# A recommendation tower: the pairwise products as one four-sample product with its diagonal blocks copied out, in place of one product per sample

## The chip, the cores and the metric

The kernel runs on one core of a Trainium2 chip. Its engines work side by side and are named as in the profile: PE (TensorE matmul) with PEld (its weight loads), DVE (VectorE), ACT (ScalarE), POOL (GpSimd, which here issues the gathers) and SP (SyncE, which here issues the plain transfers). The metric is device time in microseconds (us); lower is better. All times are medians of several executions unless one execution is named.

## The reference

For 512 samples the program looks up one row of 128 numbers in each of 26 tables, puts the sample's dense row of 128 numbers ahead of them, and forms all products between two of these 27 rows. These 351 products go with the dense row through a perceptron of three layers. All is float32.

```python
e = jnp.stack([tbl_0[ids[:, 0]], ..., tbl_25[ids[:, 25]]], axis=1)          # 512 x 26 x 128
combined = jnp.concatenate([dense[:, None, :], e], axis=1)                  # 512 x 27 x 128
interactions = jnp.einsum('bfd,bgd->bfg', combined, combined)               # 27 x 27 per sample
iu, ju = jnp.triu_indices(27, k=1)
z = jnp.concatenate([dense, interactions[:, iu, ju]], axis=1)               # 128 + 351
h = jnp.concatenate([z, dense], axis=1)                                     # 607
h = jnp.maximum(h @ W_top1 + b_top1, 0.0)                                   # 512 hidden
h = jnp.maximum(h @ W_top2 + b_top2, 0.0)                                   # 256 hidden
y = h @ W_top3
```

## The kernel before

The 512 samples are four tiles of 128 (TILES = 4, t = 0 to 3; LAST is 3). Within a tile a sample is numbered by q (0 to 31) and a slot j (0 to 3). `featT` holds everything transposed: partition = one of the 128 numbers of a row, and then [tile, q, slot, 32 columns], of which 27 are the sample's rows and 5 are padding.

Eight of the tables are looked up by one-hot matmuls (`lookup`, the first 48 us). The other 18 are gathered: POOL issues one indirect transfer for each table and tile, 72 in all, in the order of the tiles (L200), in five groups (g = 0 to 4) of four, four, four, four and two tables. For each group `turn_features(t, g)` has PE transpose the gathered rows into `tr_ps` and `store_features` has ACT copy them into `featT` (L210), which raises `tr_stored`.

A tile's work after that is, in this order:

- `gram_chunk(t, c)`, c = 0 to 3: eight values of q each. For each of the four samples of a q one matmul takes 27 columns of `featT` both as the loaded and as the moving operand and writes 27 x 27 products to the PSUM partitions 32 j to 32 j + 26 of `gram_ps` (L406). So a tile is 128 small matmuls, and the four samples of a q lie on four strips of 32 partitions.
- `arrange_pairs(t)` on DVE: it transposes the 32 x 32 blocks straight from `gram_ps` to `gramT` (L319, L335) and copies the diagonals that are needed into `pairs` (L332), in three parts.
- `turn_pairs(t)` on PE transposes the three parts into PSUM (L417), `pairs_turned(t)` on DVE copies them to `pairsT` (L343).
- `layer1(t)`: for each of four blocks of 128 hidden units one product with the dense rows (L421) and three with `pairsT` (L424); ACT applies bias and Relu (L225). Then `layer2` (L449, ACT L234) and `layer3` (L474, ACT L239).

Every engine runs its own instructions in the order in which they are written. That order is staggered by hand: while tile t's products are formed, layers of tile t - 1 and transposes for tile t + 1 stand between the chunks. The end of the program on PE is: `turn_features(3, 4)` (the last two gathers), `layer1(2)`, all chunks of tile 3, `layer2(2)`, the four dense products of tile 3, `turn_pairs(3)`, `layer3(2)`, and then the last tile's layers in a form that starts on the first third of `pairsT` (`layer1_last`, `layer2_last`), `layer3(3)`.

`gram_ps` is four banks of PSUM: [128, 2, 32, 32], a half for each parity of the tile. In the last tile free parts of it also hold results of layer 1 and turned pairs (`h1_block`, `pairs_block`). The row count of an instruction in the profile: each of these float32 products leaves two rows of PE and two of PEld, a transpose one of each.

## Time and profile before

| what | us |
|---|---|
| median of 3 runs | 124.23 |
| lowest and highest | 123.59, 126.49 |
| the profiled execution's own time | 126.49 |
| its span from first to last instruction | 124.5 |
| busy: PE, PEld | 95.5, 80.6 |
| busy: DVE, ACT, POOL | 46.8, 57.4, 75.4 |
| mean granted clock of TensorE, as a share of 2.4 GHz | 0.89 |

The profiled execution is the longest of the three: 2.0 us of its time lie outside its span, and it is 2.26 us above the median. Busy shares are averages over stages with different limits; what ends the program has to be read from the chain of waits and from the last 25 us.

### The profile page before, as it was taken

To read this page: it belongs to the slowest core of one execution; us is meant where nothing else is said; L and a number is where in the kernel's file an instruction comes from. 1 tells how busy PE (TensorE), PEld (TensorE's weight loads), DVE (VectorE), ACT (ScalarE), POOL (GpSimd) and SP (SyncE) were. 2 spreads that over 40 slices of the span, in tenths; PEclk is the share of its full clock that TensorE was granted. 3 is DMA by queue.
4 is the path that set the end of the run, shared out by engine and by line. 5 is a ranking of instruction groups with operands and counts; after the bars stand their busy time and mean duration, and the time that the engine had idled before them with its cause. 6 is when DMAs were issued, how large, how long until landed. Compare 5 with 4: busy or idle time off the path is not lost.

```text
span 124.5 us, 3369 instructions
## 1 busy us (share of the span) xinstructions
PE 95.5 (77%) x1476; PEld 80.6 (65%) x1476; DVE 46.8 (38%) x101; ACT 57.4 (46%) x91; POOL 75.4 (61%) x79
## 2 busy tenths in 40 slices
PE   5969789998599996349992393879519859939992
PEld 5946568885478884328791292669419549839890
DVE  3292979999766860004500061020430020016200
ACT  4066999999486938032037044203704332201233
POOL 3877987778887787777777777777777600000000
PEclk9999999999769999955899769999955877985999
DMA  1999999779999712222221122221212100000000
GB/s 54 248 253 297 271 226 243 211 196 251 239 295 232 213 49 58 53 61 54 61 51 54 51 55 55 55 55 53 58 45 61 47 21 0 5 5 0 0 0 1
DMA packets 5554, 13.20 MB, mean 106 GB/s; under 512 B 1862, under 2 KB 1862, under 8 KB 5540
## 3 DMA queue, kind: packets, MB, share of 16 engines
q1 hardware_dynamic: 3236, 8.27, 25.3%
q0 software_dynamic: 2304, 4.72, 14.9%
q8 instruction: 11, 0.18, 0.6%
q14 instruction: 3, 0.02, 0.1%
HBM read 12.98 MB, written 0.00 MB: 104 GB/s over the span
## 4 chain that ended last, share of the span: by engine, by line
POOL 56%; issue 19%; PE 16%; DMA 6%; POOLq 1%; ACT 1%; ACTq 0%
POOL rows L200 56%; DMA rows<-in_tbl,ids_sb 5%; PE mlp_ps L449 4%; PE mlp_ps L424 3%; PE gram_ps L406 2%; DMA ids_sb<-in_ids 1%; PE tr_ps L396 1%; PE tr_ps L424 1%; PE gram_ps L424 1%; PE mlp_ps L421 1%; POOLq L54 1%; PE mlp_ps L474 1%; PE gram_ps L421 0%; PE tr_ps L421 0%; ACT h2T L234 0%
## 5 line engine op out<-in xcount | busy, mean ns | idle before, releaser
L200 POOL DMA_INDIRECT rows<-in_tbl,ids_sb x72 | 74.6, 1036 | 22.8 <-issue 21.3
L210 ACT COPY featT<-tr_ps 128x512 f32<-128x512 f32 (+1 forms) x20 | 19.4, 982 | 21.1 <-PE tr_ps L396 21.0
L396 PE MATMUL tr_ps<-ident,rows 128*128 128x128 f32 x72 | 13.6, 316 | 17.6 <-DMA rows<-in_tbl,ids_sb 17.6
L360 DVE TENSOR_SCALAR onehot<-small_ids_sb,row_no 125x512 fp32r<-125x512 int32 x56 | 23.0, 482 | 3.5 <-DMA small_ids_sb<-in_small_ids 3.5
L396 PEld LDWEIGHTS tr_ps<-ident,rows 128*128 128x128 f32 x72 | 9.1, 155 | 21.1 <-DMA rows<-in_tbl,ids_sb 20.2
L488 PE MATMUL gram_ps<-onehot,table_hi 125*128 125x512 f32 x56 | 21.7, 404 | 1.2 <-ACT table_hi L248 1.2
L488 PE MATMUL gram_ps<-onehot,table_lo 125*128 125x512 f32 x56 | 21.4, 399 | 0.0
L319 DVE STREAM_TRANSPOSE gramT<-gram_ps 128x864 f32<-128x864 f32 x4 | 4.3, 1084 | 40.9 <-PE gram_ps L406 40.9
L406 PE MATMUL gram_ps<-featT 128*27 128x27 f32 x1024 | 13.9, 202 | 5.0 <-issue 4.6
L406 PEld LDWEIGHTS gram_ps<-featT 128*27 128x27 f32 x1024 | 11.9, 113 | 7.7 <-issue 6.1
L488 PEld LDWEIGHTS gram_ps<-onehot,table_hi 125*128 125x128 f32 x56 | 10.9, 195 | 3.7 <-ACT table_hi L248 1.3
L349 DVE TENSOR_TENSOR table_lo<-table_sb,table_hi 125x1024 fp32r<-125x1024 f32 x8 | 9.8, 1226 | 7.4 <-ACT table_hi L248 7.4
L488 PEld LDWEIGHTS gram_ps<-onehot,table_lo 125*128 125x128 f32 x56 | 10.9, 195 | 2.5
L225 ACT ACTIVATE h1T<-mlp_ps,par_sb 128x128 f32<-128x128 f32 x12 | 4.4, 368 | 16.8 <-PE mlp_ps L424 16.8
L248 ACT CAST table_hi<-table_sb 125x512 fp32r<-125x512 f32 x16 | 9.2, 626 | 6.2 <-DMA table_sb<-in_tbl 6.2
L449 PE MATMUL mlp_ps<-h1T,w_sb 128*128 128x128 f32 x64 | 11.8, 360 | 0.0
L449 PEld LDWEIGHTS mlp_ps<-h1T,w_sb 128*128 128x128 f32 x64 | 11.2, 271 | 0.2
L424 PE MATMUL mlp_ps<-pairsT,w1p_sb 117*128 117x128 f32 x72 | 10.9, 292 | 0.0
L270 ACT COPY featT<-gram_ps 128x512 f32<-128x512 f32 x8 | 8.5, 1068 | 3.7 <-PE gram_ps L488 3.7
L424 PEld LDWEIGHTS mlp_ps<-pairsT,w1p_sb 117*128 117x128 f32 x72 | 10.0, 210 | 0.0
L234 ACT ACTIVATE h2T<-mlp_ps,par_sb 128x128 f32<-128x128 f32 x8 | 2.8, 367 | 12.9 <-PE mlp_ps L449 12.9
L343 DVE COPY pairsT<-mlp_ps 117x128 f32<-117x128 f32 x10 | 2.4, 285 | 17.0 <-PE mlp_ps L417 15.1
(47 smaller groups left out, 76.4 us busy)
## 6 DMA issues: line engine op xcount, KB each, us to landing
table_sb<-in_tbl SPq DMA_DIRECT2D x8, 448.0 KB
small_ids_sb<-in_small_ids SPq DMA_DIRECT2D x8, 256.0 KB, 5.5
rows<-in_tbl,ids_sb POOLq DMA_INDIRECT x72, 3.2
w1p_sb<-in_w_pairs SPq DMA_DIRECT2D x1, 702.0 KB
w1d_sb<-in_w_dense SPq DMA_DIRECT2D x1, 512.0 KB, 7.8
w_sb<-in_w SPq DMA_DIRECT2D x1, 512.0 KB, 12.5
table_sb<-in_tbl SPq DMA_DIRECT2D x8, 52.0 KB
x_sb<-in_dense SPq DMA_DIRECT2D x1, 256.0 KB, 7.4
```

Source lines behind the costliest of these rows:

```text
L200: pool.indirect_dma_start(out=rows[:, t % 2, f, :], out_offset=None, in_=tables[f][:, :], in_offset=bass.IndirectOffsetOnAxis(ap=ids_sb[:, ...
L210: return copy(dst, src)
L225: nc.scalar.activation(h1T[:, t % 2, j, :], h1_block(t, j), ACT.Relu, bias=par_sb[:, j:j + 1]).then_inc(h1_ready, 1)
L248: nc.scalar.copy(table_hi[0:KR, i % 2, ks, :], table_sb[0:KR, i % RAW, ks, :]).then_inc(hi_ready, 1)
L270: nc.scalar.copy(dst, src).then_inc(lookup_stored, 1)
L349: nc.vector.tensor_tensor(table_lo[0:KR, i % 2, 0:LK[i], :], table_sb[0:KR, i % RAW, 0:LK[i], :], table_hi[0:KR, i % 2, 0:LK[i], :].bitcas ...
L360: nc.vector.tensor_scalar(onehot[0:KR, n % OH, :], small_ids_sb[0:KR, i % RAW, :], row_no[0:KR, kind, k:k + 1], None, ALU.is_equal).then_i ...
L396: last = nc.tensor.transpose(tr_ps[:, n % 2, i, :], rows[:, t % 2, f, :], ident[:, :])
L406: last = nc.tensor.matmul(gram_ps[SLOT * j:SLOT * j + F, t % 2, q, 0:F], one_sample, one_sample, start=True, stop=True)
L424: last = nc.tensor.matmul(h1_block(t, j), w1p_sb[0:KP, c, j * P:(j + 1) * P], pairsT[0:KP, t % 2, c, :], start=False, stop=(c == NKP - 1))
L449: last = nc.tensor.matmul(mlp_ps[:, j, 0:P], w2_sb[:, c, j * P:(j + 1) * P], h1T[:, t % 2, c, :], start=(c == 0), stop=(c == J1 - 1))
L488: return nc.tensor.matmul(out, part[0:KR, i % 2, k, :], rows_of_k[0:KR], start=start, stop=stop)
```

## The change

One matmul now handles the four samples of a q together. The loaded operand is all 128 columns of `featT[:, t, q]` (4 slots of 32, padding included) and the moving operand is 4 x 27 = 108 columns. The result is [128 partitions, 4 x 27]: the products of each of the four samples with each of the four. Only the four diagonal blocks (slot j against slot j) are wanted; the other twelve are computed and never read. `gram_ps` becomes [128, 2, 2, 512]: a chunk (two banks) for each parity of the chunk number m = 4 t + c, no longer of the tile. A new buffer `gram` in SBUF takes the diagonal blocks: for each chunk ACT copies the slots 0 and 1 and DVE the slots 2 and 3 (`store_diagonal`), each copy 32 partitions x 216 numbers, and `arrange_pairs` then reads `gram`. Chunk m may start when both engines have copied chunk m - 2. The padding of `featT` must now be zero, so the memset at the start writes that instead of PSUM.

```diff
+        gram = sb("gram", [P, 2, NQ, F])
-        gram_ps = psum("gram_ps", [P, 2, NQ, SLOT])
+        gram_ps = psum("gram_ps", [P, 2, 2, 512])
+        diag_act, diag_dve = sem("diag_act"), sem("diag_dve")
...
+        def store_diagonal(copy, t, c, s):
+
+            src = gram_ps[SLOT * s:SLOT * (s + 1), (t * NCH + c) % 2, :, 0:QB * NS * F]
+            src = src.rearrange("p b (q r g) -> p b q r g", q=QB, r=NS)[:, :, :, s, :]
+            dst = gram[SLOT * s:SLOT * (s + 1), t % 2, c * QC:(c + 1) * QC, :]
+            return copy(dst.rearrange("p (b q) g -> p b q g", q=QB), src)
...
+            def diagonals(t, c):
+                act.wait_ge(gram_done, t * NCH + c + 1)
+                if c == 0 and t >= 2:
+                    act.wait_ge(gramT_ready, 2 * (t - 1))
+                for s in (0, 1):
+                    last = store_diagonal(nc.scalar.copy, t, c, s)
+                last.then_inc(diag_act, 1)
...
             for t in range(TILES):
+                for c in range(NCH - 1):
+                    diagonals(t, c)
                 if 1 <= t < LAST:
                     hidden1(t - 1)
                 for g in turns_in(t, 0):
                     features(t + 1, g)
+                diagonals(t, NCH - 1)
...
+            def diagonals(t, c):
+                dve.wait_ge(gram_done, t * NCH + c + 1)
+                for s in (2, 3):
+                    last = store_diagonal(nc.vector.tensor_copy, t, c, s)
+                last.then_inc(diag_dve, 1)
+
             def arrange_pairs(t):
-                dve.wait_ge(gram_done, NCH * (t + 1))
-                src = gram_ps[:, t % 2, :, :].rearrange("p q g -> p g q")
-                nc.vector.transpose(gramT[:, t % 2, 0:F, :], src[:, 0:F, :]).then_inc(gramT_ready, 1)
+                dve.wait_ge(diag_dve, NCH * (t + 1))
+                dve.wait_ge(diag_act, NCH * (t + 1))
+                src = gram[:, t % 2, :, :].rearrange("p q g -> p g q")
+                nc.vector.transpose(gramT[:, t % 2, 0:F, :], src).then_inc(gramT_ready, 1)
...
-            nc.vector.memset(gram_ps[:, :, NQ // 2:NQ, :], 0.0).then_inc(pad_zero, 1)
+            nc.vector.memset(featT[:, :, :, :, F:SLOT], 0.0).then_inc(pad_zero, 1)
...
             for t in range(TILES):
-                if 1 <= t < LAST:
-                    pairs_turned(t - 1)
+                for c in range(NCH):
+                    diagonals(t, c)
+                    if 1 <= t < LAST and c == 1:
+                        pairs_turned(t - 1)
                 arrange_pairs(t)
...
             def gram_chunk(t, c):
-                if t >= 2 and c == 0:
-                    pe.wait_ge(gramT_ready, 2 * (t - 1))
+                m = t * NCH + c
+                if m >= 2:
+                    pe.wait_ge(diag_act, m - 1)
+                    pe.wait_ge(diag_dve, m - 1)
                 for i in range(QC):
                     q = c * QC + i
-                    for j in range(NS):
-                        one_sample = featT[:, t, q, j, 0:F]
-                        last = nc.tensor.matmul(gram_ps[SLOT * j:SLOT * j + F, t % 2, q, 0:F], one_sample, one_sample,
-                                                start=True, stop=True)
+                    four = featT[:, t, q, :, :]
+                    dst = gram_ps[:, m % 2, i // QB, (i % QB) * NS * F:(i % QB + 1) * NS * F]
+                    last = nc.tensor.matmul(dst.rearrange("p (s f) -> p s f", s=NS),
+                                            four.rearrange("d s f -> d (s f)"), four[:, :, 0:F],
+                                            start=True, stop=True)
                 last.then_inc(gram_done, 1)
...
                 if t == LAST:
 
-                    pe.wait_ge(gramT_ready, 2 * LAST)
+                    pe.wait_ge(diag_act, NCH * TILES - 1)
+                    pe.wait_ge(diag_dve, NCH * TILES - 1)
                     for j in range(J1):
                         layer1_dense(LAST, j)
```

The rest of the diff renames the places in `gram_ps` where the lookups, the last tile's layer 1 and its turned pairs are put (the same banks as before).

PE at the last tile, from the last two transposes of gathered rows to the turned pairs. Before (names in brackets are the semaphores waited on):

```order
L396 MATMUL tr_ps<-ident,rows 128x128 [waits tr_stored,rows_in_3_4]
...
L424 MATMUL mlp_ps<-pairsT,w1p_sb 128x128 x3
L406 MATMUL gram_ps<-featT 27x27 [waits gramT_ready,tr_stored]
L406 MATMUL gram_ps<-featT 27x27 x127
L449 MATMUL mlp_ps<-h1T,w_sb 128x128 [waits h1_ready]
...
L421 MATMUL gram_ps<-xT,w1x 128x128 x2
L417 MATMUL mlp_ps<-ident,pairs 117x128 [waits pairs_ready,h2_ready]
```

With the change:

```order
L421 MATMUL tr_ps<-ident,rows 128x128 [waits tr_stored,rows_in_3_4]
...
L452 MATMUL mlp_ps<-pairsT,w1p_sb 128x128 x3
L433 MATMUL gram_ps<-featT 128x108 [waits diag_dve,diag_act,tr_stored]
L433 MATMUL gram_ps<-featT 128x108 x7
L433 MATMUL gram_ps<-featT 128x108 [waits diag_dve,diag_act]
L433 MATMUL gram_ps<-featT 128x108 x7
L433 MATMUL gram_ps<-featT 128x108 [waits diag_dve,diag_act]
L433 MATMUL gram_ps<-featT 128x108 x7
...
L477 MATMUL mlp_ps<-h1T,w_sb 128x128 [waits h1_ready]
...
L445 MATMUL mlp_ps<-ident,pairs 117x128 [waits pairs_ready,h2_ready]
```

Nothing else moved on PE there: 128 matmuls became 32, and each chunk of 8 now waits for two copies two chunks back.

DVE at the last tile. Before:

```order
L343 COPY pairsT<-mlp_ps 117x128 [waits pairsT_done] x2
L319 STREAM_TRANSPOSE gramT<-gram_ps 128x864 [waits gram_done]
L332 COPY pairs<-gramT 128x117 [waits pairsT_done,gramT_ready]
L335 STREAM_TRANSPOSE gramT<-gram_ps 128x416
L332 COPY pairs<-gramT 128x117 [waits gramT_ready] x2
L343 COPY pairsT<-mlp_ps 117x128 [waits pairsT_done,h1_done]
```

With the change:

```order
L215 COPY gram<-gram_ps 32x216 [waits gram_done]
L215 COPY gram<-gram_ps 32x216
...
L342 STREAM_TRANSPOSE gramT<-gram 128x864 [waits diag_act,diag_dve]
L355 COPY pairs<-gramT 128x117 [waits pairsT_done,gramT_ready]
L358 STREAM_TRANSPOSE gramT<-gram 128x416
L355 COPY pairs<-gramT 128x117 [waits gramT_ready] x2
L366 COPY pairsT<-mlp_ps 117x128 [waits pairsT_done,h1_done]
```

Eight copies (two for each chunk) stand ahead of the transpose, which now waits for the copies of both engines; ACT has eight more likewise, ahead of the Relus of `layer2(2)`.

## Rows read from the trace of the kernel before

**Rows 1.** The page: PE busy time, and the chain that ended last by line.

```profile
PE 95.5 (77%) x1476; PEld 80.6 (65%) x1476; DVE 46.8 (38%) x101; ACT 57.4 (46%) x91; POOL 75.4 (61%) x79
...
POOL rows L200 56%; DMA rows<-in_tbl,ids_sb 5%; PE mlp_ps L449 4%; PE mlp_ps L424 3%; PE gram_ps L406 2%; DMA ids_sb<-in_ids 1%; PE tr_ps L396 1%; PE tr_ps L424 1%; PE gram_ps L424 1%; PE mlp_ps L421 1%; POOLq L54 1%; PE mlp_ps L474 1%; PE gram_ps L421 0%; PE tr_ps L421 0%; ACT h2T L234 0%
```

**Rows 2.** Timeline: start us, duration, engine, line; idle before it and its releaser.

```profile
93.02 1.12 PE L396 MATMUL tr_ps<-ident,rows 128*128 128x128 f32 x4 [4.00 <-DMA rows<-in_tbl,ids_sb]
...
97.98 0.94 POOL L200 DMA_INDIRECT rows<-in_tbl,ids_sb  x1 [0.30 <-issue]
...
101.30 0.69 PE L396 MATMUL tr_ps<-ident,rows 128*128 128x128 f32 x2 [1.54 <-DMA rows<-in_tbl,ids_sb]
```

**Rows 3.** Timeline of PE in the last tile: layer 1, the products, layers 2 and 1.

```profile
104.84 0.39 PE L421 MATMUL mlp_ps<-xT,w1x 128*128 128x128 f32 x2
...
105.74 0.39 PE L421 MATMUL mlp_ps<-xT,w1x 128*128 128x128 f32 x2
...
106.72 1.99 PE L406 MATMUL gram_ps<-featT 128*27 128x27 f32 x208
110.88 0.66 PE L406 MATMUL gram_ps<-featT 128*27 128x27 f32 x48 [2.17 <-issue]
...
111.48 3.57 PE L449 MATMUL mlp_ps<-h1T,w_sb 128*128 128x128 f32 x16
...
116.73 0.71 PE L424 MATMUL tr_ps<-pairsT,w1p_sb 117*128 117x128 f32 x4
```

**Rows 4.** Windows, PE alone: length, busy time (rows), granted clock, DMA share, GB/s.

```profile
101.30:104.60 3.30, 3.30 (x16) 0.52 0.00 0
...
111.48:114.70 3.22, 3.22 (x19) 0.50 0.02 5
```

**Rows 5.** Weight loads by tile: duration ns min/median/max, first and last start.

```profile
L406 PEld LDWEIGHTS gram_ps<-featT x1024: 101/105/145, 48.6 to 111.3; 128*27 128x27 f32 x171
...
L421 PEld LDWEIGHTS gram_ps<-xT,w1x x4: 192/192/192, 115.2 to 115.6; 128*128 128x128 f32 x4
```

**Rows 6.** Timeline of DVE after the last tile's products.

```profile
111.58 1.08 DVE L319 STREAM_TRANSPOSE gramT<-gram_ps 128x864 f32<-128x864 f32 x1 [11.03 <-PE gram_ps L406]
112.70 0.35 DVE L332 COPY pairs<-gramT 128x117 f32<-128x117 f32 x1
...
113.61 0.61 DVE L332 COPY pairs<-gramT 128x117 f32<-128x117 f32 x2
116.16 0.29 DVE L343 COPY pairsT<-mlp_ps 117x128 f32<-117x128 f32 x1 [1.93 <-PE gram_ps L417]
```

**Rows 7.** Groups by form: ACT copies out of PSUM, count, busy us, mean ns.

```profile
L225 ACT ACTIVATE h1T<-mlp_ps,par_sb 128x128 f32<-128x128 f32 x12 | 4.4, 368 | 16.8 <-PE mlp_ps L424 16.8
...
L284 ACT COPY xT<-tr_ps 128x512 f32<-128x512 f32 x1 | 0.6, 647 | 0.0
```

**Rows 8.** DMA queue of instructions; windows up to two stalls: all engines, clock, DMA.

```profile
q8 instruction: 11, 0.18, 0.6%
...
0.00:50.65 50.65, 43.43 (x338) 35.28 (x338) 33.77 (x69) 36.79 (x51) 38.69 (x41) 0.97 0.79 206
...
0.00:108.75 108.75, 84.12 (x1353) 70.43 (x1353) 43.56 (x93) 54.14 (x81) 75.38 (x79) 0.89 0.47 121
```

**Rows 9.** Timeline: gathers on POOL beside DVE instructions, early and later.

```profile
11.95 1.23 DVE L349 TENSOR_TENSOR table_lo<-table_sb,table_hi 125x1024 fp32r<-125x1024 f32 x1 [2.29 <-ACT table_hi L248]
...
12.13 1.96 POOL L200 DMA_INDIRECT rows<-in_tbl,ids_sb  x1 [0.30 <-issue]
...
59.24 0.95 POOL L200 DMA_INDIRECT rows<-in_tbl,ids_sb  x1 [0.30 <-issue]
...
59.64 0.61 DVE L332 COPY pairs<-gramT 128x117 f32<-128x117 f32 x2
```

**Rows 10.** Timeline of DVE at the start.

```profile
1.08 0.91 DVE L365 MEMSET gram_ps<- 128x1024 f32 x1 [0.21 <-issue]
...
5.53 1.01 DVE L360 TENSOR_SCALAR onehot<-small_ids_sb,row_no 125x512 fp32r<-125x512 int32 x2 [3.46 <-DMA small_ids_sb<-in_small_ids]
```

15 lines of the change are left out of this document (6 added, 9 removed).

## The prediction

> **What bounds the kernel now.** I read the page first, then the chain of waits, then the timeline of the last 25 us. PE has the most busy time, but more than half of the chain that ended last is POOL issuing gathers [rows 1], and that part has no matmul in it: POOL starts the last of 72 gathers at 97.98, and PE turns its rows at 101.30, after 1.54 us of idle time spent waiting for them [rows 2]. Whatever PE gains or loses earlier is absorbed as long as it is back at that wait in time. From 101.30 to the end PE is the chain: layer 1 of tile 2, the products of tile 3 from 106.72 to 111.48, layer 2 of tile 2, then tile 3's own layers from 116.73 [rows 3]. So the change is worth what it does between 106.72 and 116.73, plus anything it does to POOL. Two things in that stretch are not work: PE sits for 2.17 us in the middle of the products with nothing to wait for ("issue"), and the granted clock is 0.52 of 2.4 GHz from 101.30 to 104.60 and 0.50, the 1.2 GHz level, from 111.48 to 114.70, right behind that pause [rows 3, 4].
>
> **The products of tile 3.** Before: 4.76 us (106.72 to 111.48), of which 2.17 are the pause, so 2.6 us of work for 128 samples [rows 3]. After: 32 matmuls, two rows of PE each, so 64 rows of 108 moving columns against 128 loaded columns. No row has that shape. The nearest are the float32 products of layer 1, 128 against 128: eight rows from 104.84 to 105.74, 0.1125 us each at the full clock [rows 3]. That is the upper bound, 64 x 0.1125 = 7.2 us. If the moving columns alone set the pace, it is 108/128 of that, 6.1 us. Which it is, the loads tell: 105 ns for 27 columns and 192 ns for 128 [rows 5], 0.86 ns for each further column, so 128 columns occupy the load path for about 0.11 us, as long as the whole row of layer 1 takes. The loaded operand keeps its 128 columns here, and I take 7.2 us.
>
> **The pause.** It stands in a stretch in which PE eats over 400 instructions in 2 us. A stall at 50.65 comes after 676 rows of PE and PEld, this one at 108.75 after 2706, and the instruction queue moved 11 packets, 0.18 MB, for 2952 rows, 268 rows each [rows 1, 8]: the two lie 2030 rows apart, about eight packets of the same place in a packet. I read it as PE out of instructions until the next packet is in. With the change the products are 128 rows (PE and PEld) in 7.2 us instead of 512 in 2.6, and the pause goes. So the products go from 4.76 to 7.2 us, +2.4 us (+1.3 by the lower bound). They end, call it E, at 113.9 instead of 111.48.
>
> The Trainium skill speaks against this reading: "Runtime: NRT & Kernel Launch", section "Instruction fetch mechanics", has the fetch of the next page hidden as a rule, since the sequencer dispatches more slowly than pages fill. By that rule the pause is something else and could stay; that rival is priced below from the row. The trace shows a pause there, so at least here something is not hidden.
>
> **From E to the last tile's layer 1.** Before, `layer1_last` starts 5.25 us behind the products (111.48 to 116.73) [rows 3]. What PE does in it at the full clock: 16 rows of layer 2 (1.8 us) and eight dense ones (0.9), at 0.1125 each. In the profile the former take 3.4 us, since the clock is at 0.50 [rows 4]; without a pause there is nothing for the clock to fall on, and 1.6 us come back. But then DVE is late. Its copies and transposes: a DVE copy of 128 numbers out of PSUM takes 0.29 and a transpose of 864 takes 1.08 [rows 6], 1.07 ns per number, so 216 take 0.38 and two in a row about 0.7. On ACT 128 take 368 ns and 512 take 647 [rows 7], 0.73 ns per number, 0.43 for one and 0.8 for two. The two engines work side by side, each has a whole chunk (1.8 us) for 0.8 us of copies, and chunks alternate between two halves, so for all but the last chunk that is hidden, on ACT beside Relus that are done by then. The last one is in the open: the transpose starts at E + 0.9 instead of E + 0.1. From its start to the end of the last third of `pairs` it is 2.64 us (111.58 to 114.22) [rows 6], so that is at E + 3.5, while PE stood ready at E + 2.7. DVE's copies to `pairsT` stand behind it in its queue; from the first of them to `layer1_last` it was 0.57 us (116.16 to 116.73) [rows 3, 6]. So `layer1_last` starts at E + 4.2 with the last turn: 1.05 us less than the 5.25 of the profile, and 0.55 more than a run in which the clock did not fall (5.25 - 1.6 = 3.65). From there to the end nothing changes.
>
> **Sum.** Against the profiled execution of 126.49: +2.4 - 1.05 = +1.4 us. Against an execution without the fall of the clock: +2.4 + 0.55 = +3.0 us.
>
> **What is hidden.** Tiles 0 to 2: the products of each cost up to 7.2 - 2.6 = 4.6 us more of PE. For tile 2, the tightest, PE has 4.00 us idle before 93.02 and 1.54 before 101.30 [rows 2], together 5.5: cover enough, and if it were gone, each further microsecond would be one at the end. In tile 1 a chunk waits for DVE copies that stand behind the transposes of tile 0; that is some tenths, inside the same cover. The memset of 2,560 instead of 1,024 numbers takes 0.91 x 2.5 = 2.3 us; DVE then sat idle for 3.46 us before its first one-hot [rows 10], which hides the 1.4 more. The waits of the dense products for copies of chunk 14 are met long before.
>
> **Where the median stands.** The profiled execution is 2.26 us above the median. The two stretches at the low clock cost about 1.5 and 1.6 us in it (3.3 us of length at 0.52, and the 1.6 above); a run without either would be near 123.4, and the lowest was 123.59. So the median run has lost only part of this, and I take the middle between +1.4 and +3.0: 124.23 + 2.2 = **126.4 us**, 1.8% longer. Two per cent (2.5 us, 126.7) is about what a measurement of this kernel can tell from no change.
>
> **Rivals.**
> - The moving columns set the pace (the loads of 128 columns fit beside): 1.1 us less for the products. For it: a row of 128 x 128 is explained as well by 128 moving columns as by 128 loaded ones; against it: the load rows. It gives 124.23 + 0.3 to 1.9, so 124.5 to 126.1. Chance 0.21.
> - The pause stays. Price 2.17 us, decided by whether it hangs on the instructions passed or on something else in the products; 127.8 to 129.4. Against it: the place in the packets. Chance 0.06.
> - **Slower, by DVE in the way of the gathers.** A gather beside DVE's subtraction of two SBUF tensors took 1.96 us instead of 0.94, while the one at 59.24, beside copies to `pairs` from SBUF to SBUF, took 0.95 [rows 9]. The transposes now read SBUF. If that holds POOL up, each of the six in tiles 0 to 2 costs up to 1.0 us on the chain of gathers, which nothing hides; from the third held gather on it is over 2% by itself. At half of them, 126.4 + 3 = 129.4. The trace shows no transpose out of SBUF; the copies to `pairs` are the nearest row with one SBUF input, and they speak against it. Chance 0.07.
> - The clock: PE is busier before 101.30 and is not throttled at 101.30, which gives back the 1.5 us of the first low stretch; 124.9. Against it: PE waits for the last gathers as before. Chance 0.06.
>
> The Trainium skill, "SBUF — State Buffer", section "Who interferes with whom", says that a DVE instruction with at most one SBUF input outside the two-port modes does not contend with GpSimd. By that rule the third rival is void and the sum stands at 126.4; the gather of 0.95 beside copies with one SBUF input agrees [rows 9].
>
> **How the numbers follow.** The forecast has the remaining 0.60 and its own range is 125.6 to 127.2. The range to hold eight times in ten takes in the pace rival and the clock, and the spread of the runs: 124.7 to 128.2; it leaves out most of the second and third rivals. Over 126.7 lie four tenths of the forecast's share and those two, 0.38 in all; under 121.8 nothing but an unforeseen gain, 0.04; the rest is within 2%.
>
> **What the profile after would show.** 64 rows of products in tile 3 at 0.11 us each, without a gap in "issue"; a full clock from the products to the end; the transpose of the last tile some 0.9 us behind them, with ACT's copy as its releaser; PE waiting for DVE before the turned pairs, which it did not before; gathers 1.25 us apart and the last rows turned at about 101.3. A pace of 0.095, a gap of 2 us in the products, or gathers above 0.95 beside the transposes would each prove a step wrong.

## The result and the profile after

| what | before | after |
|---|---|---|
| median, us (runs) | 124.23 (6) | 130.12 (6) |
| lowest and highest | 123.59, 126.49 | 128.57, 134.64 |
| ratio of the times, 95% interval | | 1.0449 [1.038, 1.052] |
| span of the profiled execution | 124.5 | 128.3 |

The change makes the kernel slower by 4.5% by the ratio, some 5.6 us; the medians lie 5.9 us apart. The forecast was 126.4, its range ended at 128.2: both are missed. A ratio leaves out runs more than 1.5% above the fastest of their kernel, a median takes all of them, so the two can differ by a per cent.

The page of the changed kernel: busy times, the instruction queue, and the chain that ended last (the rows of [rows 1, 8]).

```profile
PE 107.6 (84%) x708; PEld 94.6 (74%) x708; DVE 65.3 (51%) x133; ACT 68.2 (53%) x123; POOL 77.1 (60%) x79
...
q8 instruction: 5, 0.08, 0.3%
...
POOL rows L198 58%; PE gram_ps L433 6%; PE mlp_ps L452 2%; DMA rows<-in_tbl,ids_sb 2%; PE tr_ps L452 2%; PE gram_ps L452 2%; DVE gramT L342 1%; DMA ids_sb<-in_ids 1%; PE mlp_ps L477 1%; POOLq L54 1%; PE mlp_ps L502 1%; DVE gramT L358 1%; PE mlp_ps L449 1%; DVE gram L215 1%; DVE pairs L355 1%
```

PE has fewer than half the instructions and 12 us more work. The chain is as before: gathers, then PE, but DVE now stands in it with its transposes and copies, which it did not before.

The timeline of PE in the last tile of the changed kernel (start, duration, what; idle before it and its releaser), against [rows 2, 3]:

```profile
102.32 0.44 PE L421 MATMUL tr_ps<-ident,rows 128*128 128x128 f32 x2 [0.72 <-DMA rows<-in_tbl,ids_sb]
...
106.17 7.29 PE L433 MATMUL gram_ps<-featT 128*128 128x108 f32 x64
113.30 1.97 PE L477 MATMUL mlp_ps<-h1T,w_sb 128*128 128x128 f32 x16
...
116.75 0.34 PE L445 MATMUL mlp_ps<-ident,pairs 128*117 128x128 f32 x1 [0.60 <-DVE pairs L355]
117.94 0.62 PE L445 MATMUL gram_ps<-ident,pairs 128*117 128x128 f32 x2 [0.85 <-DVE pairs L355]
...
119.02 0.71 PE L452 MATMUL tr_ps<-pairsT,w1p_sb 117*128 117x128 f32 x4
```

The products are one piece of 64 rows and have no gap in it: 106.17 to 113.30, 7.13 us, 0.111 per row. Layer 2 of tile 2 behind them takes 1.97 us where it took 3.57 [rows 3]. But then PE waits for DVE twice, 0.60 and 0.85 us. DVE and ACT in that stretch, and the clock (windows: length, busy time and rows, granted clock, DMA share, GB/s), against [rows 4, 6]:

```profile
113.50 0.78 DVE L215 COPY gram<-gram_ps 32x216 f32<-32x216 f32 x2 [1.01 <-PE gram_ps L433]
114.31 1.91 DVE L342 STREAM_TRANSPOSE gramT<-gram 128x864 f32<-128x864 f32 x1
116.26 0.35 DVE L355 COPY pairs<-gramT 128x117 f32<-128x117 f32 x1
116.52 0.98 DVE L358 STREAM_TRANSPOSE gramT<-gram 128x416 f32<-128x416 f32 x1
117.54 0.61 DVE L355 COPY pairs<-gramT 128x117 f32<-128x117 f32 x2
```

```profile
113.50 0.67 ACT L215 COPY gram<-gram_ps 32x216 f32<-32x216 f32 x2 [1.12 <-PE gram_ps L433]
```

```profile
101.30:104.60 3.30, 2.58 (x23) 1.00 0.07 20
119.90:123.30 3.40, 3.40 (x18) 0.53 0.00 0
```

The copies cost about what was foreseen (two in 0.78 us on DVE, where 0.7 was expected, and in 0.67 on ACT, where 0.8 was). The transposes do not: 1.91 and 0.98 us where the same numbers out of PSUM took 1.08 and about 0.6. The clock is full where it was 0.52 before, but it is at 0.53 (the 1.2 GHz level) in the last tile's layers, where it was full before.

The start and the last gather of the changed kernel, against [rows 2, 10]:

```profile
1.38 2.19 DVE L388 MEMSET featT<- 128x2560 f32 x1 [0.51 <-issue]
...
6.02 2.21 DVE L383 TENSOR_SCALAR onehot<-small_ids_sb,row_no 125x512 fp32r<-125x512 int32 x5 [2.13 <-DMA small_ids_sb<-in_small_ids]
```

```profile
99.80 0.94 POOL L198 DMA_INDIRECT rows<-in_tbl,ids_sb  x1 [0.30 <-issue]
```

The memset is hidden: DVE still waits 2.13 us for its first input. The last gather starts at 99.80 instead of 97.98.

**The accounts of the two profiled executions.** Cut the tail at four points that both have: T, the last gathered rows are turned; G, the products begin; E, they end; L, `layer1_last` begins.

| us | before | after | difference |
|---|---|---|---|
| to T | 101.30 | 102.32 | +1.02 |
| T to G (layer 1 of tile 2) | 5.42 | 3.85 | -1.57 |
| G to E (products) | 4.76 | 7.13 | +2.37 |
| E to L | 5.25 | 5.72 | +0.47 |
| L to the end | 7.77 | 9.28 | +1.51 |
| span | 124.5 | 128.3 | +3.8 |

Three of the five rows are not the work of the change itself: a chain of gathers that ended later, and two stretches at the low clock that lie elsewhere in each. One execution does not say which of them come with the change. So every experiment below was cut in the same way.

### The profile page after: what moved, and what is told of

Its sections match the earlier page's. It is cut to its first block, busy times and chain, and to the rows that moved or that the text cites. A ratio compares the mean times of both kernels' runs of the same rounds, so it can differ in the third digit from the quotient of the medians.

```text
span 128.3 us, 1916 instructions
## 1 busy us (share of the span) xinstructions
PE 107.6 (84%) x708; PEld 94.6 (74%) x708; DVE 65.3 (51%) x133; ACT 68.2 (53%) x123; POOL 77.1 (60%) x79
## 3 DMA queue, kind: packets, MB, share of 16 engines
q0 software_dynamic: 2304, 4.72, 14.8%
## 4 chain that ended last, share of the span: by engine, by line
POOL 58%; issue 17%; PE 15%; DVE 3%; DMA 3%; POOLq 1%; ACT 1%; ACTq 0%
POOL rows L198 58%; PE gram_ps L433 6%; PE mlp_ps L452 2%; DMA rows<-in_tbl,ids_sb 2%; PE tr_ps L452 2%; PE gram_ps L452 2%; DVE gramT L342 1%; DMA ids_sb<-in_ids 1%; PE mlp_ps L477 1%; POOLq L54 1%; PE mlp_ps L502 1%; DVE gramT L358 1%; PE mlp_ps L449 1%; DVE gram L215 1%; DVE pairs L355 1%
## 5 line engine op out<-in xcount | busy, mean ns | idle before, releaser
L198 POOL DMA_INDIRECT rows<-in_tbl,ids_sb x72 | 76.3, 1060 | 22.9 <-issue 21.6
L215 DVE COPY gram<-gram_ps 32x216 f32<-32x216 f32 x32 | 12.3, 384 | 40.2 <-PE gram_ps L433 39.9
L433 PE MATMUL gram_ps<-featT 128*128 128x108 f32 x256 | 30.0, 275 | 0.7 <-DVE gram L215 0.5
L433 PEld LDWEIGHTS gram_ps<-featT 128*128 128x128 f32 x256 | 29.2, 192 | 1.3 <-issue 0.7
L421 PE MATMUL tr_ps<-ident,rows 128*128 128x128 f32 x72 | 11.6, 281 | 12.0 <-DMA rows<-in_tbl,ids_sb 11.9
L215 ACT COPY gram<-gram_ps 32x216 f32<-32x216 f32 x32 | 10.5, 328 | 20.1 <-PE gram_ps L433 20.0
L421 PEld LDWEIGHTS tr_ps<-ident,rows 128*128 128x128 f32 x72 | 8.0, 141 | 15.6 <-DMA rows<-in_tbl,ids_sb 15.1
L477 PE MATMUL mlp_ps<-h1T,w_sb 128*128 128x128 f32 x64 | 9.3, 307 | 0.0
L477 PEld LDWEIGHTS mlp_ps<-h1T,w_sb 128*128 128x128 f32 x64 | 8.8, 220 | 0.0
L342 DVE STREAM_TRANSPOSE gramT<-gram 128x864 f32<-128x864 f32 x4 | 7.5, 1879 | 0.1
```

The source lines that it names most:

```text
L198: pool.indirect_dma_start(out=rows[:, t % 2, f, :], out_offset=None, in_=tables[f][:, :], in_offset=bass.IndirectOffsetOnAxis(ap=ids_sb[:, ...
L215: return copy(dst.rearrange("p (b q) g -> p b q g", q=QB), src)
L342: nc.vector.transpose(gramT[:, t % 2, 0:F, :], src).then_inc(gramT_ready, 1)
L421: last = nc.tensor.transpose(tr_ps[:, n % 2, i, :], rows[:, t % 2, f, :], ident[:, :])
L433: last = nc.tensor.matmul(dst.rearrange("p (s f) -> p s f", s=NS), four.rearrange("d s f -> d (s f)"), four[:, :, 0:F], start=True, stop=True)
L477: last = nc.tensor.matmul(mlp_ps[:, j, 0:P], w2_sb[:, c, j * P:(j + 1) * P], h1T[:, t % 2, c, :], start=(c == 0), stop=(c == J1 - 1))
```

## The experiments

**Theories.** A: the long tail behind the products is the price of the drain as such, copies and longer queues. B: it is the transposes, which read `gram` with the q of a sample 27 numbers apart. C, formed after the first runs: part of the cost is a low clock that has moved onto a stretch that nothing covers. Besides, the reading of the pause and of the pace had to be tried. The expectations of e1 and e2 use the letters A, B and C for three readings of the slow transposes, all within B here: the odd stride of 27, any stride in SBUF, any source in SBUF. From e13 on, theory C is the one named here. The kernel before was run again beside each set: its medians were 123.78 (first set), 124.43 (e4, e6, e7, e8), 123.75 (e9 to e12), 124.75 (e13 to e16) and 124.08 (e17, e18).

### The transposes out of SBUF

**e1_pad32**: rows of `gram` 32 numbers apart, as in PSUM.

```diff
-        gram = sb("gram", [P, 2, NQ, F])
+        gram = sb("gram", [P, 2, NQ, SLOT])
...
-                src = gram[:, t % 2, :, :].rearrange("p q g -> p g q")
+                src = gram[:, t % 2, :, 0:F].rearrange("p q g -> p g q")
```

> The changed kernel with the rows of gram in SBUF 32 numbers apart instead of 27, nothing else. In the changed kernel the transpose of 864 numbers takes 1.88 us out of SBUF, against 1.08 out of PSUM before, and the one of 416 takes 0.98 against 0.61. Theory A (the odd stride of 27 costs): the two fall to about 1.08 and 0.61, the last tile's layer 1 starts 1.2 us earlier, time 128.9 against 130.1. Theory B (a source in SBUF read with any stride is slow) and theory C (any source in SBUF is slow): 1.88 and 0.98 stay, time 130.1 within 0.5.

Median 128.32; ratio 1.0435 [1.017, 1.070].

**e2_qinner**: q innermost in `gram`, so that the transposes read neighbouring numbers and the copies write with a stride instead.

```diff
-        gram = sb("gram", [P, 2, NQ, F])
+        gram = sb("gram", [P, 2, F, NQ])
...
-            return copy(dst.rearrange("p (b q) g -> p b q g", q=QB), src)
+            return copy(dst.rearrange("p g (b q) -> p b q g", q=QB), src)
...
-                src = gram[:, t % 2, :, :].rearrange("p q g -> p g q")
+                src = gram[:, t % 2, :, :]
```

> The changed kernel with gram laid out so that the 32 values of q lie next to each other: the transposes read SBUF without a stride, and the copies write with one. Theory A and theory B (strides): transposes 1.08 and 0.61, time down by 1.2 us, less what the copies lose by a strided output (0.38 and 0.33 now; up to 0.2 each). Theory C (any source in SBUF is slow): 1.88 and 0.98 stay and the time is 130.1 or more.

Median 127.49; ratio 1.0445 [1.030, 1.059]. Groups of DVE by form (count, busy us, mean ns), first of e1, then of e2:

```profile
L215 DVE COPY gram<-gram_ps 32x216 f32<-32x216 f32 x32 | 12.3, 384 | 44.5 <-PE gram_ps L433 44.2
L342 DVE STREAM_TRANSPOSE gramT<-gram 128x864 f32<-128x864 f32 x4 | 6.8, 1702 | 0.1
```

```profile
L215 DVE COPY gram<-gram_ps 32x216 f32<-32x216 f32 x32 | 17.1, 534 | 39.2 <-PE gram_ps L433 38.9
L342 DVE STREAM_TRANSPOSE gramT<-gram 128x864 f32<-128x864 f32 x4 | 4.3, 1078 | 0.3
L358 DVE STREAM_TRANSPOSE gramT<-gram 128x416 f32<-128x416 f32 x4 | 2.4, 600 | 0.0
```

The same 864 numbers take 1.88 us at a stride of 27, 1.70 at 32 and 1.08 at 1, and with neighbours an SBUF source is as fast as PSUM was. So it is the stride in SBUF that makes the transposes slow, neither the odd 27 nor SBUF as such. The copies get dearer for it (534 instead of 384 ns), so E to L falls from 5.7 only to 4.87. Neither layout moves the ratio beyond its interval. The Trainium skill, "SBUF — State Buffer", section "Door 1: The DMA port swizzle (why `[64,N]` ≈ `[32,N]`)", names lines of 16 bytes and a penalty for each access that crosses to a new one; 1.88 and 1.70 us against 1.08 agree with it in kind, though not in that 27 costs more than 32. The transposes out of PSUM with a stride of 32 took 1.08 us and showed no such price.

**e5_nodrain**: the four-sample products alone. The diagonal blocks are not copied and the transposes read PSUM, so its output is not that of the reference.

```diff
...
-                dve.wait_ge(diag_dve, NCH * (t + 1))
-                dve.wait_ge(diag_act, NCH * (t + 1))
-                src = gram[:, t % 2, :, :].rearrange("p q g -> p g q")
+                dve.wait_ge(gram_done, NCH * (t + 1))
+                src = gram_ps[:, 1, :, :].rearrange("p b (q g) -> p g (b q)", g=SLOT)[:, 0:F, :]
...
```

> The changed kernel's matmuls alone: all copies of the diagonal blocks are left out, and the transposes read 27 x 32 numbers of the last two chunks' PSUM banks, so the output is not the reference's. If the drain (copies in the open and slow transposes) is what was mis-sized: transposes 1.08 and 0.61, all of pairs ready 2.75 us behind the products instead of 4.85, last tile's layer 1 3.6 to 3.8 us behind them instead of 5.7, no fall of the clock at the end; 126.6 to 128.0 us, 2 to 3% over the kernel before. If the matmuls cost it: 129 or more, over 4%.

Median 127.05; ratio 1.0419 [1.017, 1.066]. Products 7.13 us, transposes 1.08 and 0.60, E to L 3.73: the 3.65 that the prediction had for a tail at the full clock and without copies. In the tail the drain is 2.0 us (5.72 against 3.73). But without any drain the median is still 3.3 us above the kernel before, so theory A is at most a part of the cost.

**e10_drain_alone**: the counterpart, the small products of before with the copies into `gram` and the transposes out of it. A copy takes 432 numbers here, two chunks at once.

```diff
+        gram = sb("gram", [P, 2, NQ, F])
...
+            part, qs = slice(SLOT * s, SLOT * (s + 1)), slice(2 * b * QC, 2 * (b + 1) * QC)
+            return copy(gram[part, t % 2, qs, :], gram_ps[part, t % 2, qs, 0:F])
...
```

> The other half of the change alone: the one-sample products as before, but their blocks are copied to gram in SBUF (rows 27 apart) and transposed from there. Since two chunks share a PSUM bank, the copies run for each bank, 432 numbers each. If the drain is the part that was mis-sized: products with their pause as before (4.8 us), copies in the open about 1.2 us, transposes 1.88 and 0.98, the last tile's layer 1 6.0 to 6.2 us behind the products instead of 5.25, PE waits about 1 us for DVE; 0.8 to 2.2 us slower than before, ratio 1.006 to 1.018. If the drain costs nothing of its own: 1.00.

Median 125.36; ratio 1.0208 [1.014, 1.028]. The first transpose is 1.87 us here too and the second 1.00, the two copies in the open are 1.23 instead of 0.78, and E to L is 6.08 against 5.25. By the medians the halves come to 3.3 + 1.6 = 4.9 us, near the whole; by the ratios they come to 6.3%, more than the 4.5 or 5.2% of the whole. The intervals are too wide for a closer account.

**e3_memset_late**: the memset of the padding behind the one-hots instead of ahead of them.

```diff
-            nc.vector.memset(featT[:, :, :, :, F:SLOT], 0.0).then_inc(pad_zero, 1)
...
+            nc.vector.memset(featT[:, :, :, :, F:SLOT], 0.0).then_inc(pad_zero, 1)
```

> The changed kernel with the memset of the padding moved behind the last one-hot work on DVE. In the profile of the changed kernel the last gather starts at 99.80 instead of 97.98, and the gathers that are longer than before all lie in the first 45 us. Theory D (the 2.19 us memset delays DVE's first instructions, and this shifts DVE's work against the gathers): the last gather is back at 98.0, time down by 1 to 1.8 us, 128.3 to 129.1. Rival (the gathers' chain varies by itself, or another part of the change moves it): last gather anywhere from 98 to 100, and the time within 0.5 of 130.1.

Median 129.56; ratio 1.0432 [1.020, 1.067], as the changed kernel. No cost of the memset shows, and in this profile T is 100.88. Over all runs of this document T lies between 99.64 and 101.30 in eight profiles with the small products (mean 100.66) and between 100.06 and 102.32 in twelve with the four-sample ones (mean 100.96). The means are 0.3 us apart, well within the spread, so most of the 1.02 us of the first profile is chance.

### The pause and the pace

**e6_before_again**: the kernel before as a kernel of its own.

> The kernel before, unchanged, as a control: what its second profile shows of the pieces that differ between executions. Expected: ratio 1.00 within 1%. If the pause in the last tile's products is a matter of instructions passed, it is there again, about 2.2 us behind 208 rows of products; if the last gather's start (97.98 before, 99.80 with the change, 97.9 to 99.0 in four other kernels) varies by itself, it may lie up to 1 us away from 97.98. The fall of the clock may come in another place or not at all.

Median 124.42 against 124.43; ratio 1.0085 [0.9995, 1.0175]. That is how well two equal kernels agree here. The pause is there again:

```profile
104.53 1.99 PE L406 MATMUL gram_ps<-featT 128*27 128x27 f32 x208
109.06 0.66 PE L406 MATMUL gram_ps<-featT 128*27 128x27 f32 x48 [2.54 <-issue]
109.65 3.58 PE L449 MATMUL mlp_ps<-h1T,w_sb 128*128 128x128 f32 x16
```

It stands behind the same 208th row, and layer 2 is slow behind it again (3.58 us).

**e4_shift**: before, with 32 small matmuls that nobody reads, early in the program.

```diff
+            for i in range(32):
+                nc.tensor.matmul(mlp_ps[0:F, 0, 0:F], ident[:, 0:F], ident[:, 0:F], start=True, stop=True)
```

> The kernel before with 32 small matmuls (27 x 27, 128 rows of PE and PEld) more at the start, where PE waits for the first table; their results are never read. If the pauses hang on how many instructions have passed, each pause comes 128 rows earlier in the program's own work: the last tile's pause behind about 144 instead of 208 rows of products (64 rows of PE less), its length 1.5 to 2.5 us. If it hangs on the products (a bank, a chunk's end): it stays behind 208 rows.

```profile
104.57 1.43 PE L406 MATMUL gram_ps<-featT 128*27 128x27 f32 x144
107.16 1.16 PE L406 MATMUL gram_ps<-featT 128*27 128x27 f32 x112 [1.16 <-issue]
108.26 2.05 PE L449 MATMUL mlp_ps<-h1T,w_sb 128*128 128x128 f32 x16
```

One run, 122.73. The 32 matmuls are 64 rows of PE and as many of PEld, and the pause comes exactly 64 rows of PE earlier, after 144 instead of 208. It hangs on how many instructions have passed, not on the products. That the wait is for further instructions fits this place, but no row shows the wait itself. It is also shorter here, and behind it layer 2 takes 2.05 us, not 3.58. The Trainium skill, "Runtime: NRT & Kernel Launch", section "Instruction fetch mechanics", has the fetch of instructions hidden as a rule. If these pauses are the fetch, as their place in the count suggests, then among small matmuls as dense as these it is not hidden, by the 1.16 to 2.54 us of these rows.

**e7_interleave**: before, with each chunk of tile 3 laid behind a block of layer 1 of tile 2.

```diff
+                    for j in range(J1):
...
+                        layer1_dense(t, j)
+                        for c in range(NKP):
+                            layer1_pairs(t, j, c)
+                        if j == 0:
+                            pe.wait_ge(tr_stored, turn(LAST, NG - 1) + 1)
+                        gram_chunk(LAST, j)
```

> The kernel before with the four chunks of the last tile set between the four blocks of layer 1 of tile 2, so that PE never takes 512 instructions in a row that fast. If the pause is PE out of instructions: it shrinks to under 0.8 us or is gone, layer 1 and products together take 6.2 to 7.2 us at the full clock instead of 3.6 + 4.8, and the clock has nothing to fall on; 1.5 to 3 us faster, 121 to 122.7 by the first runs of the kernel before, ratio 0.975 to 0.988. If the pause has another cause in the products themselves: 2.2 us of it stay in or between the chunks and the ratio is 1.00 within 1%.

```profile
102.24 0.74 PE L406 MATMUL gram_ps<-featT 128*27 128x27 f32 x64
...
104.00 0.98 PE L406 MATMUL gram_ps<-featT 128*27 128x27 f32 x64
...
106.00 0.74 PE L406 MATMUL gram_ps<-featT 128*27 128x27 f32 x64
...
107.76 0.86 PE L406 MATMUL gram_ps<-featT 128*27 128x27 f32 x64
108.55 2.05 PE L449 MATMUL mlp_ps<-h1T,w_sb 128*128 128x128 f32 x16
```

Median 123.03 against 124.43; ratio 0.9972 [0.990, 1.004]. With slower matmuls between the small ones there is no pause: T to E is 7.57 us instead of 9.06 (e6), and E to L 3.73 instead of 5.26. The gain in the profiled tail, 3.0 us, is more than the median shows (1.4), and by the ratio the two kernels are the same.

**e8_pace**: the changed kernel with seven sets of 24 float32 matmuls of different shapes behind its end.

```diff
+            for load, move in ((P, P), (P, 108), (P, 54), (64, P), (64, 54), (27, 27), (P, 27)):
+                for i in range(24):
+                    nc.tensor.matmul(mlp_ps[0:load, 1, 0:move], xT[:, 0, 0:load], xT[:, 1, 0:move],
```

> The changed kernel with matmuls appended behind its result, 24 each, of loaded x moving columns 128 x 128, 128 x 108, 128 x 54, 64 x 128, 64 x 54, 27 x 27 and 128 x 27; their results are never read. In the last tile the new products of 128 x 108 went at 0.111 us a row, as 128 x 128 does. If the loaded columns set the pace: 128 x 54 and 128 x 27 at 0.10 to 0.11 us a row too, 64 x 54 at about 0.055. If there is a fixed cost instead: 64 x 54 and 27 x 27 stay near 0.1. 64 x 128 is at 0.11 either way, by its moving columns.

The groups of PE by form in three stretches of 3 us (loaded columns stand behind the asterisk, moving ones at the shape's end) and one of 2 us:

```profile
L610 PE MATMUL mlp_ps<-xT 128*128 128x108 f32 x29 | 3.4, 275 | 0.0
...
L610 PE MATMUL mlp_ps<-xT 128*128 128x54 f32 x29 | 3.4, 275 | 0.0
...
L610 PE MATMUL mlp_ps<-xT 128*64 128x128 f32 x29 | 3.4, 274 | 0.0
...
L610 PE MATMUL mlp_ps<-xT 128*64 128x54 f32 x33 | 2.1, 222 | 0.0
```

128 loaded columns go at 29 rows in 3 us, with 108 moving or with 54 alike. 64 loaded with 128 moving go at the same pace, and only where both are small (64 with 54: 36 rows in 2 us, 33 of them of that form) is it faster, 0.06 us per row. So the larger of the two numbers sets the pace, and for the product of the change that is the 128 loaded ones. The rival of the moving columns is void.

### The clock

**e11_after_again**: the changed kernel as a kernel of its own.

> The changed kernel again, unchanged, as a control. The products 7.1 us without a pause, transposes 1.88 and 0.98 us, the last tile's layer 1 5.7 us behind the products in every profile. Open: whether the clock falls behind the two waits for DVE (0.60 and 0.85 us before), and where the last gather starts (97.9 to 99.8). Ratio 1.04 to 1.05.

Median 129.34 against 123.75; ratio 1.0522 [1.042, 1.063]. G to E 7.13 and E to L 5.69 as before; L to the end 7.79, so the low clock in the last layers of the first profile is not there each time. But T to G is 5.48.

**e9_fill**: the changed kernel with five matmuls that nobody reads in the two waits for DVE.

```diff
+                    if t == LAST and c < 2:
+                        for i in range(2 + c):
+                            nc.tensor.matmul(mlp_ps[:, 0, 256:256 + P], w1x[:, 0:P], xT[:, t, :], start=True, stop=True)
```

> The changed kernel with five matmuls more in the last tile, two in PE's wait for the first third of pairs and three in its wait for the second; their results are never read. They take 0.45 and 0.67 us and should fit in waits of 0.60 and 0.85. If PE's idle time there lets the clock fall in the last layers (1.46 us in the profile of the changed kernel): no fall, and up to 1.5 us less on average than the changed kernel in the same call. If the fall has another cause: no difference within 0.3 us.

Median 129.09; ratio 1.0395 [1.027, 1.052]: 0.25 us less than e11 by the medians, and the intervals of the two ratios overlap, so no gain is shown. L to the end is 7.80, but T to G 6.75.

**e12_qinner_fill**: the same in e2.

> The changed kernel with both: gram with q next to each other, which the second experiment showed to bring the transposes back to 1.08 and 0.60, and two matmuls in the one wait for DVE that is left (0.47 us); their results are never read. Last tile's layer 1 4.8 us behind the products instead of 5.7, no fall of the clock behind it; 1 to 2.5 us less than the changed kernel, ratio 1.025 to 1.035. If it reaches 1.01, the matmuls alone cost less than the 2.4 us of the profile.

Median 127.78, ratio 1.0376 [1.028, 1.047]; E to L 4.88, T to G 4.72. Against e9 the better layout is worth 1.3 us by the medians, 0.2% by the ratios and 0.86 us from E to L in the profiles. The fillers at this place show no gain.

What these have in common is T to G, layer 1 of tile 2, which takes 3.85 us at the full clock. In the nine profiles with the four-sample products so far (after, e1, e2, e3, e5, e8, e9, e11, e12) it was 3.85, 6.49, 5.27, 7.55, 3.84, 6.35, 6.75, 5.48 and 4.72, mean 5.6. In four with the products of before (before, e6, e4, e10) it was 5.42, 3.94, 4.06 and 3.95, mean 4.3. In the latter PE sits idle about 4 us before 93, and layer 2 of tile 1 behind it is at the low clock for most of its length (2.85 to 3.62 us), where waits for gathers cover it. In eight of the nine the clock is full there. Hence theory C.

The idle time behind that layer, ahead of the fourth group of tile 3's gathers, goes with it. Here are that layer and the transposes behind the wait, first in the profile of the changed kernel, then in e11:

```profile
95.51 3.37 PE L477 MATMUL mlp_ps<-h1T,w_sb 128*128 128x128 f32 x16
99.90 0.66 PE L421 MATMUL tr_ps<-ident,rows 128*128 128x128 f32 x4 [1.02 <-DMA rows<-in_tbl,ids_sb]
```

```profile
93.91 1.95 PE L477 MATMUL mlp_ps<-h1T,w_sb 128*128 128x128 f32 x16
98.37 0.66 PE L421 MATMUL tr_ps<-ident,rows 128*128 128x128 f32 x4 [2.51 <-DMA rows<-in_tbl,ids_sb]
```

In the seven profiles in which layer 1 of tile 2 is slow, PE had been idle there for 2.50 to 2.65 us. In the two in which it is at the full clock it had been idle for 1.02 (after) and 1.94 us (e5). It does not hold for every kernel: in the profile before it was 0.51 us, and layer 1 of tile 2 was slow all the same. The next four fill the idle stretch ahead of the last gathers.

**e13_after_keep**: the change with ten matmuls that nobody reads, eight ahead of the last wait but one for gathers and two ahead of the last.

```diff
+                fill = {3: 8, 4: 2}.get(g, 0) if t == LAST else 0
+                if fill:
+                    pe.wait_ge(diag_act, 12)
+                    pe.wait_ge(diag_dve, 12)
+                    for i in range(fill):
+                        nc.tensor.matmul(gram_ps[:, 0, 0, 0:P], w1x[:, 0:P], xT[:, 0, :], start=True, stop=True)
```

> The changed kernel with ten float32 matmuls of 128 x 128 whose result nobody reads: eight between layer 2 of tile 1 and the wait for the fourth group of the last gathers, two ahead of the wait for the fifth. They fill some 1.8 us of the 2.5 us that PE sits idle before about 98. Theory C (part of the change's cost is the low clock that has moved from the covered stretch behind 93 us onto layer 1 of tile 2, which nothing covers): the granted clock from 101 to 104 is near 1.00 in the profile, from the start of layer 1 of tile 2 to the first product it is 3.85 us instead of 5.5 to 6.8, and the median falls by 1 to 1.5 us against the changed kernel, to about 128.0 to 128.5, 1.030 of the kernel before. Rival: the clock there falls for another reason, or costs nothing at the median; the median stays within 0.4 us of 129.3 to 130.1.

Windows of PE from 101 to 104, first of e11, then of e13, which differ by the ten matmuls:

```profile
101.00:104.00 3.00, 3.00 (x16) 0.50 0.00 0
```

```profile
101.00:104.00 3.00, 3.00 (x29) 1.00 0.02 5
```

Median 126.52 against 124.75; ratio 1.0266 [1.017, 1.036]. T to G is 3.85 and the clock stays full; in the same 3 us PE gets through 29 rows instead of 16. The change costs 1.8 us by the medians instead of 5.6 to 5.9, more of a gain than expected; by the ratio it costs 3.3 us instead of 5.6 to 6.5. PE's idle time ahead of the fourth group is 0.75 us here.

**e15_nodrain_keep**: the same ten in e5, whose output is again not that of the reference.

> The four-sample products alone (the copies of the diagonal blocks are left out, and the transposes read PSUM, so that the result is not that of the reference), with the same ten matmuls. Without them it was 3.3 us behind the kernel before, of which the products explain 2.4. Theory C: about 125.6 to 126.3, +1.2 to +2.0 over the kernel before, with a full clock from 101 to 104. Rival: 127.0, as without them.

Median 125.30; ratio 1.0132 [1.004, 1.022], where e5 had 1.0419. T to G is 3.85, as it was in the profile of e5, so the two profiles do not show the gain. The runs do: the mean granted clock of a whole run was 0.947 to 0.959 in the four of e5 and 0.972 to 1.00 in the five of e15.

**e16_qinner_keep**: the same ten in e2.

> The changed kernel with the diagonal blocks stored with q innermost (so that the transposes read neighbouring numbers) and the ten matmuls: the best form of the change that the runs point to. The layout brought 1 to 1.8 us, theory C says 1 to 1.5 more: 126.2 to 127.0, 1.017 to 1.025 of the kernel before. Rival: 127.5 to 127.8 as without the ten. In neither case does it reach the kernel before.

Median 125.84; ratio 1.0206 [1.011, 1.030]: the best form of the change, and still not as fast as the kernel before. T to G is 3.85, against 5.27 in e2.

**e14_interleave_keep**: ten, eight and two of them ahead of the last three waits in e7.

```diff
+                fill = {2: 10, 3: 8, 4: 2}.get(g, 0) if t == LAST else 0
```

> The kernel before with the chunks of tile 3 laid between the blocks of layer 1 of tile 2 (which ran at 123.0), and matmuls that nobody reads ahead of three of the last waits for gathers: ten, eight and two. Theory C says little can be gained here, since the clock from 101 on was already full in four of five profiles of this order; 122.6 to 123.2. If the clock in the covered stretch had a price after all, up to 1 us less. A median above 123.8 would say that fillers cost something by themselves.

Median 121.49 against 124.75; ratio 0.9867 [0.979, 0.995]. It gained some 1.5 us over e7 by the medians, more than theory C allowed, although layer 2 of tile 1 was at the low clock once more (3.38 us, covered). So fillers might help any kernel, and that needed a control.

**e17_before_keep**: these 20 matmuls in the otherwise untouched kernel before.

> The control that the ten matmuls need: the kernel before, untouched but for matmuls that nobody reads, ten, eight and two ahead of the last three waits for gathers. With fillers the changed kernel fell from 1.045 to 1.052 of the kernel before to 1.027. Theory C (the low clock sits on the open stretch only with the four-sample products): the kernel before gains little, 0 to 0.5 us, so 123.9 to 124.4 where the kernel before is 124.4; the change then costs some 2.5 us against its own kind. Rival: idle stretches of PE ahead of the last gathers cost any of these kernels the same 1.5 to 2 us, and the fillers say nothing of the change; then 122.4 to 123.0, and with fillers on both sides the change costs as much as without, about 4 us or more.

Median 122.64 against 124.08; ratio 0.999 [0.993, 1.005]. By the ratios the fillers bring the kernel before nothing and the changed one 1.8 to 2.6% (from 1.0449 and 1.0522 to 1.0266). By the medians they bring 1.4 us here, and 3.8 us or more there. Neither theory's figures are met cleanly; by either measure some 2 us or more are the changed kernel's own. And the pause once more:

```profile
105.16 1.66 PE L411 MATMUL gram_ps<-featT 128*27 128x27 f32 x168
108.91 0.96 PE L411 MATMUL gram_ps<-featT 128*27 128x27 f32 x88 [2.09 <-issue]
109.80 3.42 PE L454 MATMUL mlp_ps<-h1T,w_sb 128*128 128x128 f32 x16
```

20 matmuls are 40 rows of PE, and the pause comes after 168 rows, 40 before the 208th.

**e18_interleave_keep2**: e14 again.

> The fastest version again, unchanged: the kernel before with the chunks of tile 3 between the blocks of layer 1 of tile 2, and ten, eight and two matmuls ahead of the last waits. It was 121.49 against 124.75 on one chip. If that is real, 121.2 to 122.0 here, 2 to 2.5% under the kernel before and 1 to 1.5 us under the kernel with the fillers alone; if the first result was chance, 123.0 as with the interleaving alone.

Median 121.48 against 124.08 in 12 runs; ratio 0.9883 [0.983, 0.993]. The gain over the kernel before has come twice: 1.2% by the ratio, 2.1% by the medians. This version, which is without the change, is faster than both kernels. T to G to E to L: 1.26, 5.93, 3.73 us.

## Why the prediction was wrong

**The products: right.** Foreseen 7.2 us and +2.4; measured 7.13 and +2.37 in the profiles, and 7.13 in every further profile with them. The loaded columns set the pace here, as taken.

**The pause: right.** It is gone with the change, and e4 and e17 show that it sits at a place in the count of instructions. The working behind it was weaker than it reads: 2030 rows at 268 a packet are 7.6 packets and not eight, so the two stalls do not lie at the same place in a packet by these figures.

**The copies in the open: right.** The transpose starts at E + 1.0; E + 0.9 was foreseen. The memset is hidden, as said, and no cost of the products of tiles 0 to 2 shows beyond the 0.3 us of T. The gathers beside the transposes stay at 0.94 us. The Trainium skill, "SBUF — State Buffer", section "Who interferes with whom", has no contention between POOL and a DVE instruction with one SBUF input such as these, outside the modes in which DVE uses two ports; the 0.94 us agree.

**The first step that failed: "from its start to the end of the last third of `pairs` it is 2.64 us".** The duration was read from a transpose out of PSUM and carried over to one that reads SBUF with a stride of 27 numbers. It is 3.84 us (114.31 to 118.15), 1.2 more, all of it in the two transposes. With 0.1 more ahead of it and 0.2 behind it `layer1_last` starts at E + 5.72, not at E + 4.2: a term that was mis-sized by 1.5 us. The trace before had shown no transpose out of SBUF, and the text said so where it spoke of the gathers, but it bounded only POOL's price by that and not DVE's own.

**The second: the fall of the clock behind the pause was taken for chance.** The forecast stood in the middle between an execution with it (+1.4) and one without (+3.0). In each of the four profiles in which the pause was over 2 us (before, e6, e10, e17) layer 2 took 3.42 to 3.65 us; only with the short pause of e4 and with none was it 2.05. So the 5.25 us from E to L is the normal case, and the sum for the profile was the right one to take. With the measured E to L it is +2.4 + 0.5 = +2.9 us. That is near the +3.0 of the prediction by luck: the drain was 1.5 us too cheap there, and the two sums of the prediction happen to lie 1.6 us apart.

**The third, and the largest: "without a pause there is nothing for the clock to fall on".** That was true from 106 to 119. But the low stretch behind 93, which waits for gathers had covered, went away as well, and in seven of nine profiles of the changed kernel and its variants without fillers ahead of the gathers one appeared on layer 1 of tile 2, in the open. By the means of T to G that is 5.6 - 4.3 = 1.3 us, and the low stretch at the very end, in two of the nine (L to the end 9.28 and 9.42 instead of 7.8), adds 0.3. Of the 5.6 us that makes 2.9 for the steps of the prediction with their measured sizes, 1.6 for the clock, 0.3 for T by the means, and 0.8 that no profile shows. With fillers on both sides (e13 against e17) the steps stand almost alone: products +2.5, E to L +0.4, together 2.9 us, and the ratios 1.0266 and 0.999 are 2.8% apart, 3.4 us. The range was missed for this reason: with the steps alone at their measured sizes the sum is 124.23 + 2.9 = 127.1, inside the range, and with the 1.6 of the clock it is 128.7, outside. The only rival on the clock had it get better. (The chances over 126.7 add up to 0.24 + 0.06 + 0.07 = 0.37, not 0.38; nothing hangs on it.)

**What stays open.** The low clock on layer 1 of tile 2 goes away when the idle stretches ahead of the last gathers are filled: the profiles of e13 and e16 show it against e11 and e2, and the granted clocks of the runs of e15 against e5. Why the four-sample products move it from one place to the other is not shown: in the seven slow profiles PE is at the full clock up to about 96 and then idle for 2.5 to 2.65 us, in the kernel before it is idle for 4.00 us ahead of 93 [rows 2]. That this order of idle and busy decides it is argued from the rows, and the low clock at 101.30 in the profile before, behind waits of 0.51 and 1.54 us, speaks against so simple a rule. Open as well is why the fillers lower the median of the kernel before by 1.4 us while its ratio stays, and which of the gathers' own variation is due to anything on the other engines.

## What to carry to other kernels

Fewer instructions are not less work: a product of four samples at once fills the array with blocks nobody reads, and in float32 its price was set by its 128 loaded columns, 2.7 times that of the small matmuls without their pause. When a result is moved to another memory, every later reader has to be priced anew from its access pattern, not from its old duration. And before a stretch at a low clock is counted as gained, look at what the engine does ahead of it and which waits cover it: it may come back where nothing does. In the changed kernel ten matmuls in an idle stretch gave back 1.8 to 2.6% by the ratios; in the kernel before twenty gave nothing by the ratio.

## What the runs showed of the hardware

- A 32 x 32 block transpose on DVE of 128 x 864 float32 numbers out of SBUF took 1.88 us at a stride of 27 numbers, 1.70 at 32 and 1.08 at 1; out of PSUM it took 1.08 at 32. Copies of 32 x 216 out of PSUM took 384 ns on DVE and 328 on ACT into near neighbours, and 534 and 523 with a stride of 32 at the destination.
- Float32 matmuls back to back go at the pace of the larger of loaded and moving columns: about 0.11 us per row at 128, 0.06 at 64 with 54.
- PE stood still for 1.16 to 2.54 us, with nothing to wait for, among small matmuls, and the place moved by 64 and by 40 rows of PE when 32 and 20 matmuls were put ahead. Behind the long pauses the granted clock was at the 1.2 GHz level for some 3.3 us (16 rows in 3.4 to 3.65 us instead of 2.0); behind the one of 1.16 us it was full.
- Layer 1 of tile 2 (T to G) took 4.72 to 7.55 us in seven of nine profiles with the four-sample products, each time behind an idle stretch of PE of 2.50 to 2.65 us, and 3.85 in the other two and in all three with ten matmuls in the idle stretches. In the windows read, the granted clock there was 0.50 without them (e11) and 1.00 with them (e13).
